# A chunked GRU: turn 0 of a chunk with reset gate and product from a guess made earlier

### What is the reference?

```python
xz = seq @ W_z; xr = seq @ W_r; xh = seq @ W
def step(h, xs):
    z = sigmoid(xzt + h @ U_z + vz)
    r = sigmoid(xrt + h @ U_r + vr)
    hh = tanh(xht + r * h @ U + vh)
    return (1.0 - z) * h + z * hh
```

### What does the change do?

`RESETS` goes from (0, 2, 3, 4, 5) to (1, 3, 4, 5). For turn 0, the stage `input_shares` now also computes the sigmoid of the reset gate's share, multiplies it with the guess, and stores the product; `gru` loads it beside the guess. The addition of `x` moves from turn 0 to turn 1, one of the squares from turn 0 to turn 4. The seeds of the first chunk and the waits for loaded shares are adapted. `carry`, a small array, is allocated for the first stages only.

```diff
-RESETS = (0, 2, 3, 4, 5)
+RESETS = (1, 3, 4, 5)
...
@@ input_shares, SyncE @@
                     for q in range(PER_TILE):
                         sp.dma_start(g.guess[i, q], guess[:, :, q * CH:(q + 1) * CH]).then_inc(guess_stored, 16)
+                    sp.wait_ge(rh_guessed, i + 1)
+                    for q in range(PER_TILE):
+                        sp.dma_start(g.guess_rh[i, q], rh0[:, :, q, :]).then_inc(guess_stored, 16)
@@ input_shares, ScalarE @@
                                 act.wait_ge(guessed, i)
+                                act.wait_ge(guess_stored, 2 * 16 * PER_TILE * i)
+                            nc.scalar.activation(rh0[:], by_time(shares[:, :, R]), ACT.Sigmoid).then_inc(reset_done, 1)
                             nc.scalar.activation(z0[:], by_time(shares[:, :, Z]), ACT.Sigmoid).then_inc(gates_done, 1)
@@ input_shares, VectorE @@
                     nc.vector.tensor_tensor_scan(flat(guess), flat(keep0), flat(gain0), 0.0, ALU.mult, ALU.add
                                                  ).then_inc(guessed, 1)
+                    dve.wait_ge(reset_done, i + 1)
+                    dve.wait_ge(guessed, i + 1)
+                    nc.vector.tensor_tensor(rh0[:], rh0[:], guess[:, :, 0:TILE].rearrange("p k (q t) -> p k q t", t=CH),
+                                            ALU.mult).then_inc(rh_guessed, 1)
...
                         dve.wait_ge(stored, 3 * 16 * (i + 1))
+                        if i >= 1 and n == 1:
+                            dve.wait_ge(reset_done, i)
@@ gru, SyncE @@
                         sp.dma_start(guess[b][:], guesses[b * CHUNKS + after_c]).then_inc(guess_loaded[b], 16)
+                        sp.dma_start(guess_rh[b][:], guesses_rh[b * CHUNKS + after_c]).then_inc(guess_loaded[b], 16)
@@ gru, TensorE @@
                         if gate == C:
-                            if k <= EXACT:
-                                pe.wait_ge(rh_done[b], c * (EXACT + 1) + k + 1)
+                            if k == 0:
+                                pe.wait_ge(guess_loaded[b], 2 * 16 * (c + 1))
+                            elif k <= EXACT:
+                                pe.wait_ge(rh_done[b], c * EXACT + k)
                             else:
                                 pe.wait_ge(rh_step_done[b], c * FINE + k - EXACT)
-                            step = rh16[b][:] if k <= EXACT else rh_step(b, k)
+                            step = guess_rh[b][:] if k == 0 else rh16[b][:] if k <= EXACT else rh_step(b, k)
@@ gru, ScalarE @@
                     if k == EXACT:
                         fine_h(0)
+                    if k == EXACT + 1 and followed:
+                        square_steps(c - 1, EXACT + 2)
                     candidate(0)
...
-                    if k == 0 and followed:
-                        square_steps(c - 1, EXACT + 2)
@@ gru, VectorE @@
-                        if k == 0:
-                            nc.vector.tensor_tensor(rh16[b][:], r16[b][:], guess[b][:], ALU.mult).then_inc(rh_done[b], 1)
-                        elif k <= EXACT:
+                        if k <= EXACT:
...
-                    if k == 0 and followed:
+                    if k == 1 and followed:
                         add_x(c)
```

More of the change, by code:

```diff
@@ L60, in constants @@
     g.every = sb("every", [P, P], BF16)
-    g.carry = sb("carry", [P, E, BLOCKS], F32)
     g.thresholds = sb("thresholds", [P, T * B // ROWS], F32)
@@ L810, in input_shares @@
         shares = sb("shares", [P, PER_TILE, 3, KD, CH])
-        z0 = sb("z0", [P, KD, PER_TILE, CH], F16)
+        z0, rh0 = [sb(n, [P, KD, PER_TILE, CH], F16) for n in ("z0", "rh0")]
         keep0, gain0, guess = [sb(n, [P, KD, TILE + 2], F16) for n in ("keep0", "gain0", "guess")]
@@ L827, in input_shares @@
         stored = sem("stored")
-        gates_done = sem("gates_done")
+        gates_done, reset_done, rh_guessed = sem("gates_done"), sem("reset_done"), sem("rh_guessed")
         cleared, gain_done, begun, guessed = sem("cleared"), sem("gain_done"), sem("begun"), sem("guessed")
@@ L866, in _ @@
                 sp.wait_ge(stored, 3 * 16 * (TILES + 1))
-                sp.wait_ge(guess_stored, 16 * PER_TILE * TILES)
+                sp.wait_ge(guess_stored, 2 * 16 * PER_TILE * TILES)
                 sp.wait_ge(base_loaded, 16 * TILES)
@@ L1023, in guess_states @@
                     if i >= 1:
-                        dve.wait_ge(guess_stored, 16 * PER_TILE * i)
+                        dve.wait_ge(guess_stored, 2 * 16 * PER_TILE * i)
                     flat = lambda t: t[:].rearrange("p k t -> p (k t)")
@@ L1076, in gru @@
         long = [P, KD, ROW]
-        share_in, guess, x_add = sb("share_in", [P, 3, KD, CH]), sb("guess_in", flat, F16), sb("x_add", flat)
+        share_in, x_add = sb("share_in", [P, 3, KD, CH]), sb("x_add", flat)
+        guess, guess_rh = sb("guess_in", flat, F16), sb("guess_rh_in", flat, F16)
         keep, gain = sb("keep", long), sb("gain", long)
@@ L1106, in gru @@
         shares, guesses = g.shares.rearrange("i q p c k t -> (i q) p c k t"), g.guess.rearrange("i q p k t -> (i q) p k t")
+        guesses_rh = g.guess_rh.rearrange("i q p k t -> (i q) p k t")
         streams = range(B)
@@ L1134, in _ @@
                     sp.dma_start(guess[b][:], guesses[b * CHUNKS]).then_inc(guess_loaded[b], 16)
+                    sp.dma_start(guess_rh[b][:], guesses_rh[b * CHUNKS]).then_inc(guess_loaded[b], 16)
                 with sp.Fori(0, CHUNKS // PER_TILE) as i, sp.Fori(0, PER_TILE) as q:
@@ L1154, in _ @@
                     sp.wait_ge(share_loaded[b], 16 * (CHUNKS + 1))
-                    sp.wait_ge(guess_loaded[b], 16 * (CHUNKS + 1))
+                    sp.wait_ge(guess_loaded[b], 2 * 16 * (CHUNKS + 1))
             @block.tensor
@@ L1179, in seed @@
                     def seed(b, gate, ahead=1):
-                        if ahead == 0 and not followed and k == 0:
-                            if gate == R:
+                        if not followed and k == 0 and (ahead == 0 or gate == R):
+                            if gate == Z:
                                 pe.wait_ge(share_loaded[b], 16)
@@ L1185, in seed @@
                             pe.wait_ge((r_done, z_done, cand_done)[gate][b], resets(c, k) if gate == R else n + ahead)
-                            if gate == R and k + ahead == TURNS:
+                            if gate == Z and k + ahead == TURNS:
                                 pe.wait_ge(share_loaded[b], 16 * (c + 2))
@@ L1195, in total @@
                         if gate == C:
-                            if k <= EXACT:
-                                pe.wait_ge(rh_done[b], c * (EXACT + 1) + k + 1)
+                            if k == 0:
+                                pe.wait_ge(guess_loaded[b], 2 * 16 * (c + 1))
+                            elif k <= EXACT:
+                                pe.wait_ge(rh_done[b], c * EXACT + k)
                             else:
                                 pe.wait_ge(rh_step_done[b], c * FINE + k - EXACT)
-                            step = rh16[b][:] if k <= EXACT else rh_step(b, k)
+                            step = guess_rh[b][:] if k == 0 else rh16[b][:] if k <= EXACT else rh_step(b, k)
                         elif k == 0:
-                            pe.wait_ge(guess_loaded[b], 16 * (c + 1))
+                            pe.wait_ge(guess_loaded[b], 2 * 16 * (c + 1))
                             step = guess[b][:]
@@ L1223, in turn @@
                     if k == 0 and not followed:
-                        for gate, b in ((R, 0), (Z, 0), (R, 1), (C, 0), (Z, 1)):
+                        for gate, b in ((Z, 0), (C, 0), (Z, 1)):
                             seed(b, gate, 0)
@@ L1334, in fine_rh @@
                     def fine_rh(b):
-                        act.wait_ge(rh_done[b], (c + 1) * (EXACT + 1))
+                        act.wait_ge(rh_done[b], (c + 1) * EXACT)
                         nc.scalar.activation(rh_fine[b][:], rh16[b][:], ACT.Copy, scale=1 / LOW
@@ L1656, in build @@
     g.guess = dram("first_guess", [TILES, PER_TILE, P, KD, CH], F16)
+    g.guess_rh = dram("first_guess_rh", [TILES, PER_TILE, P, KD, CH], F16)
     rows4 = lambda w, j: w[j * P:(j + 1) * P, :].rearrange("p (k q) -> p k q", q=P)
@@ L1675, in build @@
         with ExitStack() as raw_space:
+            g.carry = sb("carry", [P, E, BLOCKS], F32, raw_space)
             raw = sb("raw_units", [P, RAW, KD, P], F32, raw_space)
```

### What does the profiler show before the change?

The page is one execution under the profiler, slowest core; times in us unless marked ns, Lnnn a source line. Parts: engine busy times, 40 slices in busy tenths (PEclk is TensorE's granted clock), DMA queues, the critical chain, the costliest instruction groups (busy, mean ns, idle before and its releaser), DMA issues. The chain is left out here.

```text
span 2154.4 us, 43149 instructions
## 1 busy us (share of the span) xinstructions
PE 1932.6 (90%) x17191; PEld 1631.1 (76%) x17191; DVE 1226.8 (57%) x2046; ACT 954.3 (44%) x1644; POOL 192.7 (9%) x246
## 2 busy tenths in 40 slices
PE   7689999999997999956998987888888899899897
PEld 3377888888886888845886866888888888888886
DVE  2632222323225555534556535888888888888887
ACT  1211110111104555531334244777777777777777
POOL 0004720000000111122222100000000000000000
PEclk9899999999998999987999998999999999999999
DMA  8778731111015444445665632111111111111111
GB/s 307 240 328 335 262 128 58 58 58 58 2 56 155 149 151 153 154 160 182 238 212 198 205 127 89 56 54 54 54 54 54 54 54 54 54 54 54 54 54 63
DMA packets 126730, 262.84 MB, mean 122 GB/s; under 512 B 26421, under 2 KB 59445, under 8 KB 118090
## 3 DMA queue, kind: packets, MB, share of 16 engines
q1 hardware_dynamic: 108106, 201.14, 27.0%
q0 software_dynamic: 18560, 60.83, 7.9%
HBM read 144.49 MB, written 117.44 MB: 122 GB/s over the span
## 5 line engine op out<-in xcount | busy, mean ns | idle before, releaser
L1163 PE MATMUL gate_b<-steps,u_hi 128*128 128x128 f16 x4096 | 255.0, 219 | 63.5 <-DVE steps L1470 59.3
L1163 PEld LDWEIGHTS gate_b<-steps,u_hi 128*128 128x128 f16 x4096 | 229.8, 98 | 87.8 <-DVE steps L1470 74.6
L1392 DVE TENSOR_TENSOR_SCAN h_b<-keep_b,gain_b 128x520 f32<-128x520 f32 (+1 forms) x224 | 278.2, 1242 | 15.4 <-DVE gain_b L1451 2.9
L601 DVE TENSOR_TENSOR plain<-plain,factor_s 128x512 f32<-128x512 f32 x64 | 44.0, 688 | 376.3 <-PE factor_s L528 345.0
L565 ACT ACTIVATE plain<-up_s 128x512 f32<-128x512 f32 x64 | 38.3, 598 | 454.4 <-PE up_s L528 454.4
L1163 PE MATMUL gate_b<-h_b,u_hi 128*128 128x128 f16 x2560 | 164.0, 219 | 21.8 <-DVE h_b L1392 20.0
L1163 PEld LDWEIGHTS gate_b<-h_b,u_hi 128*128 128x128 f16 x2560 | 148.5, 97 | 36.0 <-DVE h_b L1392 31.0
L1322 ACT ACTIVATE cand_b<-gate_b 128x512 f32<-128x512 f32 (+1 forms) x224 | 133.8, 598 | 81.5 <-PE gate_b L1163 79.6
L909 PE MATMUL in_bank<-in_x_hi,w_hi 128*128 128x512 f32 x384 | 156.2, 407 | 3.2 <-DVE in_x_lo L1009 3.2
L910 PE MATMUL in_bank<-in_x_lo,w_hi 128*128 128x512 f32 x384 | 153.5, 400 | 0.0
L911 PE MATMUL in_bank<-in_x_hi,w_lo 128*128 128x512 f32 x384 | 152.9, 398 | 0.0
(11 more groups left out here) (225 smaller groups left out, 4256.1 us busy)
## 6 DMA issues: line engine op xcount, KB each, us to landing
share_in_b<-input_shares SPq DMA_DIRECT2D x34, 768.0 KB, 5.2
input_shares<-in_shares SPq DMA_DIRECT2D x24, 1024.0 KB, 4.0
x_sorted<-nothing_s SPq DMA_DIRECT2D x1, 18432.0 KB, 48.1
rt_x_in<-x_sorted SPq DMA_DIRECT2D x72, 256.0 KB, 2.7
routed_rows<-rt_rows POOLq DMA_DIRECT2D x72, 256.0 KB, 2.5
plain<-x_t SPq DMA_DIRECT2D x17, 1024.0 KB, 6.7
x_rows<-in_x_dram SPq DMA_DIRECT2D x10, 1024.0 KB, 8.5
x_t<-x_cols SPq DMA_DIRECT2D x8, 1024.0 KB, 10.7
```

What stands on the lines that cost most here:

```text
L1163: ins = nc.tensor.matmul(to[:, m, :], weights[:, k, m * P:(m + 1) * P], columns[:, k, :], start=False, stop=m == KD - 1 and k == KD - 1, s ...
L1392: return nc.vector.tensor_tensor_scan(flat(to), flat(keep), flat(gain), 0.0, ALU.mult, ALU.add)
```

### What were the times without the change?

| what | value |
|---|---|
| time, median of 3 runs | 2155.56 us (2154.53 to 2160.21) |
| time of the profiled execution | 2156.12 us, its span 2154.4 us |
| TensorE (PE) busy | 1932.6 us, 90% of the span |
| VectorE (DVE) busy | 1226.8 us, 57% |
| ScalarE (ACT) busy | 954.3 us, 44% |
| PE busy in the 100 us from 1600, within `gru` | 89.85 us |
| DVE busy in the same 100 us | 81.62 us |
| ACT busy in the same 100 us | 73.43 us |
| mean of one scan of a chunk (L1392), x224 | 1.242 us |
| idle of PE before matmuls on `steps`, ended by DVE | 59.3 us |
| idle of PE before matmuls on `h_b`, ended by DVE | 20.0 us |

### Faster or slower?

New time over old: 0.9938, so faster.

Timed in turn with the kernel before on the same chip, the changed kernel takes 2145.43 us (median of five, 2141.37 to 2147.08) where the kernel before takes 2159.24 us (median of five, 2154.53 to 2160.93): a ratio of 0.9938, 95% interval 0.992 to 0.9956. That is 13.8 us, or 0.6%, less; by the interval it is between 9.5 and 17.3 us.

What follows compares the result with a forecast made beforehand. The prediction took TensorE, busy nine tenths of the GRU stage, with VectorE close behind, as the bound, read turn by turn. 2155.6 - 26 (GRU chunks) + 4 (end of the shares stage) gave 2134 us, range 2124 to 2146.

Steps and rivals of the forecast that it cites:

- the end of the stage: Stage of the shares, behind the last tile: the product and four more stores lie on the path, about 4 us.
- Main cause of the gain: GRU stage: two gates and two seeds less in a chunk save 1.6 us a chunk, 26 us in 16 chunks.
- Turn 0: GRU chunk: waits for no reset gate; four gates and six seeds, about 5.1 us, where it took 7.25.
- turn 1: GRU chunk: six gates, seeds, addition of x on VectorE and transposes, about 7.5 us, where it took 5.93.
- turn 2: GRU chunk: 3.9 us of matmuls, but VectorE's scans, products and differences make it 6.1 us, where it took 7.14.
- the 2.3 us of matmuls: GRU chunk: two gates and two seeds less free 2.3 us of TensorE, of which not all comes back.
- the six seeds: GRU chunk, turn 0: six seeds beside four gates, each seed adding roughly 0.25 us on TensorE.
- The square: GRU stage: moved to turn 4, it falls into ScalarE's 2.08 us gap and costs nothing.
- The failed step: Stage of the shares, TensorE nearly always busy: extra sigmoid and extra product (1.22 us) hide in seven tiles.
- The path to the other side: VectorE eats the GRU gain; late sigmoid delays the next tile's split 1.5 us in each of eight; 2168 us; slower 0.03.
- Its other half: GRU stage, in the slower case (0.03): VectorE, now in the way in turns 1 and 2, eats the whole gain.
- the forecast's sum: Whole kernel: 26 us less in the GRU stage, 4 us more behind the last tile, from 2155.6 to 2134 us.

### Why was the prediction right in the GRU stage and wrong in the stage of the shares?

The forecast was 2134 us with 2124 to 2146 as the range; the changed kernel took 2145.4 us where the kernel before took 2159.2. The direction was right, but the gain was under two thirds of what was forecast (13.8 us, where 21.6 were forecast). The time is inside the range by 0.6 us only, and two of its five runs were above it, at 2146.7 and 2147.1: that the median fell inside is luck. The measured outcome is a gain of about 26 us in the GRU stage, of which new work in the stage of the shares took back about 13, because it was put in front of work that TensorE waits for. The forecast had the first right and, of the second, only the end of the stage.

- **Main cause of the gain.** A chunk of the GRU needs two reset gates and two seeds less. With this part alone (the guess loaded in place of the product, so that its results differ but not the amount of work) the kernel took 2131.05 us where the kernel before took 2156.87, 25.8 us less; in the traces the GRU stage falls from 848.1 to 822.2 us. The forecast was 26 us, 1.6 us in each of 16 chunks; a chunk measures 50.64 us in place of 52.27, 1.63 less.
- **How that sum came about.** Turn 0 was put at 5.1 us, turn 1 at 7.5 and turn 2 at 6.1, the other turns at what they were. Measured are 5.01, 7.73 and 5.60 us, and turn 6 grew from 6.04 to 6.39 us. Nearly the whole gain is in turn 0, which took 7.25 us before. Turns 1 and 2 together take 13.33 us where they took 13.07, and had been put at 13.6. That the 2.3 us of matmuls taken from TensorE would not all come back, because of VectorE, was right: TensorE's waits for VectorE grew by 0.87 us a chunk, before turn 3 from 1.24 to 1.53 us, and in turn 6, where the forecast had nothing, from 1.34 to 1.63 and from 1.08 to 1.37 us.
- **Turn 6 and the seeds.** The lines of turn 6 and of the first matmuls of turn 0, first in the kernel before, then in the changed one:

```profile
1562.22 1.96 PE L1163 MATMUL gate_b<-steps,u_hi 128*128 128x128 f16 x32 [1.34 <-DVE steps L1470]
1563.99 0.47 PE L1188 MATMUL gate_b<-share_in_b,ident_r 128*128 128x512 f32 x1
1565.55 1.07 PE L1163 MATMUL gate_b<-steps,u_hi 128*128 128x128 f16 x16 [1.08 <-DVE steps L1470]
...
1567.63 0.72 PE L1188 MATMUL gate_b<-share_in_b,ident_r 128*128 128x512 f32 x2
1568.26 2.85 PE L1163 MATMUL gate_b<-guess_in_b,u_hi 128*128 128x128 f16 x48
```

```profile
1514.27 1.96 PE L1177 MATMUL gate_b<-steps,u_hi 128*128 128x128 f16 x32 [1.63 <-DVE steps L1484]
1517.60 1.07 PE L1177 MATMUL gate_b<-steps,u_hi 128*128 128x128 f16 x16 [1.37 <-DVE steps L1484]
...
1519.68 1.14 PE L1202 MATMUL gate_b<-share_in_b,ident_r 128*128 128x512 f32 x3
1520.66 1.07 PE L1177 MATMUL gate_b<-guess_in_b,u_hi 128*128 128x128 f16 x16
```

Before, the seeds of the reset gates for turn 0 stood in front of matmuls that wait for VectorE (the one at 1563.99 is the second of them). They are gone, and the waits are longer by what they took: 3.33 us pass from the first of these matmuls to the second in both kernels. What lengthens turn 6 is the seed of the reset gate for turn 1, which the program now issues ahead of turn 0's first gate: three seeds from 1519.68 to 1520.66, 0.98 us, where there were two from 1567.63 to 1568.26, 0.63 us. It is one of the six seeds that the forecast put into turn 0. With it turn 0 takes 5.36 us, not 5.1: the seeds were put at 0.25 us each, and one between two gates delays the next gate by about 0.32 us (1521.53 to 1521.85 in the changed kernel). This is read from the order of the code and the traces; no run moved a seed alone. So turn 0 was put 0.26 us too short and turns 1 and 2 together 0.27 us too long, and that the two misses cancelled is luck.
- **The square.** It was said to fall into ScalarE's gap of 2.08 us in turn 4 and to cost nothing. The gap is 0.19 us after the change and is still ended by TensorE, and turn 4 keeps its length (9.85 us, before 9.86).
- **The failed step: that the extra sigmoid and the extra product hide in seven of the eight tiles.** They do not; that stretch grew from 307.2 to 319.2 us, 12.0 us. With the part in the stage of the shares alone, its stores included, the kernel before became 13.1 us slower (2170.0 us). The forecast looked at how busy TensorE is and how idle the other two are, and not at what stands behind the new instructions in their order. The sigmoid was put ahead of the split of the next tile's input, in which ScalarE makes the high parts, VectorE the low parts from them, and TensorE waits for the low parts. There were 0.82 us to spare: in the kernel before the low parts were ready at 1098.89 us and the new tile's first matmul started at 1099.71. The sigmoid moves all behind it by 1.80 us, which leaves 0.98 us a tile as an estimate; moving it gave 1.13 back. With the sigmoid, and its wait for the stores before it, moved behind the split and nothing else changed, the kernel took 2136.1 us in place of 2145.4 and the period of a tile fell from 36.96 to 35.83 us. With the product on VectorE moved too, behind the results that free TensorE's transposes, it took 2131.3 us and the period was 35.32 us, that of the kernel before. So the work itself does hide in the tiles; its place did not let it.
- **The path to the other side.** The forecast's way to a slower kernel named this cost, a late sigmoid that holds up the split of the next tile, 1.5 us in each of eight tiles. It was right as a mechanism, and wrongly left out of the sum. Measured are 1.64 us in a tile, in seven of them, of which the place of the sigmoid is 1.13 and that of the product 0.51. Its other half, that VectorE would eat the whole gain in turns 1 and 2, did not come: these two became 0.26 us longer in a chunk. Its 2168 us also left out the 4 us that the forecast itself put at the end of the stage.
- **The end of the stage.** Behind the last tile, four us were put on the path, for the product and four more stores. It took 2.65 us more (13.61 to 16.26), because the product hides: VectorE makes it from 1300.92 to 1302.15 while SyncE still issues the first four stores, and only the issue of the second four (2.71 us) is on the path.

```profile
1300.85 2.61 SPq L841 DMA_DIRECT2D first_guess<-in_guess  x4
1300.92 1.23 DVE L1034 TENSOR_TENSOR in_rh<-in_rh,in_guess 128x2048 f16<-128x2048 f16 x1
...
1303.50 2.71 SPq L844 DMA_DIRECT2D first_guess_rh<-in_rh  x4
```

This is the timeline of SyncE's queue and of the product on VectorE in the changed kernel, at the end of the stage of the shares. So the forecast's sum, -26 + 4, stands against -25.9 + 12.0 + 2.7 read from the traces; in the two executions shown, 3.5 us of scatter in the stages ahead came off as well.

The Trainium skill states in "Perfetto Trace Analysis", section "Optimizing Scalar/DVE Operations", that of an instruction's profiled latency the write-acknowledgement part overlaps with the next instruction. The trace agrees: the three ScalarE instructions of 1.90 us in the changed kernel start 1.80 us apart (1092.37, 1094.17, 1095.97), so one more of them delays what follows by 1.80 us, not by 1.90.

### What carries over to other kernels?

An engine that is idle two thirds of the time (ScalarE, 107.9 us busy of the 337 us from 960 to 1297 in the kernel before) can still hold up the busiest one: ask of each instruction that is added what stands behind it on its own engine, who waits for that, and how many microseconds early it is ready now. Here 0.8 us of spare time met 1.8 us of new work, and the same instruction a few places later was free. When a change takes work off one stage and puts a little into another, time the two parts apart: here -25.8 and +13.1 us stood behind a plain -13.8, and the order of two instructions alone was worth 14.1 us, as much as the change itself.

### What did the runs show of the hardware?

Two things were not expected. A stage with spare time on ScalarE and VectorE took in 1.9 us and 1.2 us of new work in each tile with no change of its period to a hundredth (35.32 us), once the new sigmoid stood behind the split and the new product behind `in_x`, and with 128 KB more to store four times per tile. And the chunk's load of the shares takes longer to land with the changed GRU stage, which loads a second guess beside it: 7.2 us in the median where it was 5.2. It is 7.0 to 7.3 us in the four kernels with that stage and 4.8 to 5.2 in the two without; that the second load is the reason is not shown. The row of the changed kernel:

```profile
share_in_b<-input_shares SPq DMA_DIRECT2D x34, 768.0 KB, 7.2
```

Within the chunks TensorE does not wait for it: its waits for this load are two, both ahead of the first chunk, 23.2 us together where they were 20.1.
